# Reordering the opening of a fused cross-attention and MLP block: loads, first scores, key copies, and the prologue's normalisation

## The chip, the core and the metric

The kernel runs on one core of one Trainium2 chip. The metric is the device time of one execution in microseconds. Engines are named as the profile names them: PE (TensorE), DVE (VectorE), ACT (ScalarE), POOL (GpSimd) and SP (SyncE, which here issues nearly all DMAs).

## What is computed

One block of cross-attention followed by an MLP, for B = 16 batches of N = 256 rows with C = 128 channels, a context of M = 64 rows for each batch, H = 16 heads of D = 8, all in float32:

```python
xq  = layer_norm(x, qn_w, qn_b);  ctx = layer_norm(context, cn_w, cn_b)
q   = (xq @ q_w).reshape(B, N, H, D)
kv  = (ctx @ kv_w).reshape(B, M, 2, H, D);  k, v = kv[:, :, 0], kv[:, :, 1]
attn = einsum('bnhd,bmhd->bhnm', q, k) * D ** -0.5
attn = softmax(where(xa_mask[:, None], -finfo.max, attn), axis=-1)
x = x + einsum('bhnm,bmhd->bnhd', attn, v).reshape(B, N, C) @ proj_w + proj_b
h = layer_norm(x, n2_w, n2_b)
out = x + gelu(h @ fc1_w + fc1_b, approximate=False) @ fc2_w + fc2_b
```

## The kernel before

Every engine has its own hand-written instruction list, and semaphores join them. There are three parts.

**Prologue.** The rows lie on 128 partitions: the context in NC = 8 tiles `cs`, x in NT = 32 tiles `xs`, loaded in three groups (tiles 0 to 7, 8 to 15, 16 to 31; semaphores `ld_x[0..2]`). SP issues the loads in the order of lines 249 to 259: `ident_m`, `cs`, first group of x, `vec`, `ident`, the mask twice (`mkw`, `mktw`), the first half of the weights `w`, second group of x, second half of `w`, third group of x. POOL issues four more (lines 344 to 347: `row`, `hsel`, `vsel`, `rsel`). DVE takes the statistics of the context (line 698) and calls `variance`; ACT takes the logarithm and exponential of the variance (`seeds`); DVE refines them (`inverse_std`) and normalises the context, four tiles a call (`context_normalised`, line 711). Ahead of its first `seeds` ACT spreads a 64x64 identity into `km` and `rsel` (line 466, three instructions). PE transposes the context (`context_transposed`) and multiplies it by the key weights (`keys(0)` and `keys(1)`, eight batches each). ACT rounds the keys to the high half of a two-part fp32r number (`k_high`), DVE makes the low half (`k_low`, line 737), and SP copies both into the slot layout `ks` (`key_slots`, line 272). In the same way `normalise` (ACT), `x_transposed` (PE), `x_copied` (ACT), `project_q` (PE), `q_high` (ACT) and `q_low` (DVE, line 743) make the queries of one batch, and SP's `slots(b)` copies them: one DMA to `qm` (line 281) and two to `qs` after the high half, two more to `qs` after the low half (line 284). `values(n)` makes the values of four batches in a PSUM bank, and `v_copied(n)` takes them out.

**Attention loop.** `steps` runs step i = 0 to 14, with 0 and 1 and the last ones written out. In step i PE makes `scores(i, k)` for k = 0 to 3 (the scores that are exponentiated), `scores_for_max(i + 2, k)` (the same scores laid out so that DVE can reduce them over the context, `maxima`, line 751), `max_transposed(i + 1)` (line 962), the projection of the queries of batch i + 3, and the numerator and denominator of batch i - 1. `max_transposed(b)` needs all four `maxima` of b. `scores_for_max(b, 0)` needs `km` of b from POOL and `qm` of b from SP. `scores(b, k)` needs the exponentials of two calls before, as it writes the same bank. Engines take their instructions strictly in the order written: a wait holds all that stands behind it.

**MLP.** Eight chunks of four tiles each, on PE mostly; the change does not touch it.

SP's order in the opening of the loop is written out by hand in lines 288 to 318:

```python
            sp.wait_ge(mask_ready, 1)
            for b in range(2):
                copy_mask(sp, b, b)
            key_slots(0)
            for b in range(2):
                slots(b, b)
```

and it goes on with masks 2 and 3, slots 2, key slots 1, slots 3, mask 4, slots 4, key slots 2, mask 5, slots 5, key slots 3, mask 6, and then a loop of slots and masks.

## Time and profile before

| | us |
|---|---|
| median of 3 runs | 201.88 (200.49 to 203.6) |
| time of the profiled execution | 201.99 |
| span from its first to its last instruction | 200.2 |
| what lies around the span | 1.79 |

Busy time of the engines over the span: PE 173.1 us, DVE 127.1, ACT 120.7, POOL 101.6. The mean granted TensorE clock is 0.982 of full speed. A profile line gives an engine, a line of the kernel, output and input tiles, and either a start time or sums; "<-" behind a duration names what ended the idle time before the instruction.

### The profile page before, as it was taken

The page shows a single profiled execution, that of the slowest core. Times are in us where ns is not written, and L with a number is a line of the kernel's source. Part 1 is how long each engine was busy: PE and PEld are TensorE (multiplying, and loading weights), DVE is VectorE, ACT ScalarE, POOL GpSimd, SP SyncE. Part 2 cuts the span into 40 slices and gives each one's busy share as a digit, 9 for nine tenths or more (in the row PEclk, how much of TensorE's full clock was granted, in tenths as well). Part 3 has the DMA queues.
Part 4 walks back from the last instruction along what each step waited for, and adds up shares of the span by engine and source line. Part 5 has one row for each costly group of instructions (what it writes and reads, how often), then busy time and mean ns, then how long its engine had stood idle before and what let it go on. Part 6 is the DMA issues. An engine that isn't in the chain of part 4 may idle for free.

```text
span 200.2 us, 4514 instructions
## 1 busy us (share of the span) xinstructions
PE 173.1 (86%) x1500; PEld 143.1 (72%) x1500; DVE 127.1 (64%) x350; ACT 120.7 (60%) x245; POOL 101.6 (51%) x86
## 2 busy tenths in 40 slices
PE   0045698979869999999999999889899999999984
PEld 0042478867667788777887778656788998999874
DVE  5589999946535796778867788658497434141111
ACT  6235668767717787777877766734888256336500
POOL 7502299588908777987779777320052022202200
PEclk9999799999969999999999999999999999999999
DMA  4997457565485546444536443000001011001112
GB/s 122 229 412 208 156 182 207 165 183 163 126 237 160 137 132 174 142 134 131 157 133 181 129 137 109 0 0 5 0 0 54 2 52 52 27 25 56 52 44 61
DMA packets 24112, 23.40 MB, mean 117 GB/s; under 512 B 2384, under 2 KB 22992, under 8 KB 23968
## 3 DMA queue, kind: packets, MB, share of 16 engines
q1 hardware_dynamic: 23936, 22.90, 38.5%
q0 software_dynamic: 160, 0.30, 0.9%
q8 instruction: 9, 0.15, 0.3%
q14 instruction: 7, 0.06, 0.1%
HBM read 4.32 MB, written 2.10 MB: 32 GB/s over the span
## 4 chain that ended last, share of the span: by engine, by line
PE 66%; DVE 16%; DMA 6%; SPq 5%; ACT 4%; issue 2%; DVEq 0%; ACTq 0%
PE bank L903 62%; DMA ident<-in_ident 4%; DVE stats L681 3%; DVE mc L751 2%; SPq L272 2%; DMA qm<-qhl 2%; PE bank L1106 2%; PE bank L936 1%; ACT pt L569 1%; SPq L284 1%; DVE allm L668 1%; PE bank L962 1%; DVE cn L711 1%; DVE mean L654 1%; DVE khl L737 1%
## 5 line engine op out<-in xcount | busy, mean ns | idle before, releaser
L751 DVE TENSOR_REDUCE mc<-bank 128x8 f32<-128x512 f32 x64 | 40.8, 680 | 5.2 <-PE bank L903 5.2
L368 POOL TENSOR_TENSOR km<-ks,hsel 32x1024 fp32r<-32x1024 f32 x16 | 30.1, 1883 | 27.5 <-PE bank L903 19.9
L569 ACT ACTIVATE pt<-bank 128x512 f32<-128x512 f32 x64 | 36.6, 598 | 5.5 <-PE bank L903 5.1
L903 PE MATMUL bank<-qs,kbd 128*128 128x256 f32 x128 | 34.7, 299 | 1.8 <-ACT vraw L549 0.6
L625 ACT ACTIVATE pt<-bank,b 128x512 f32<-128x512 f32 x32 | 21.7, 689 | 19.3 <-PE bank L903 19.2
L445 POOL TENSOR_TENSOR cs<-x,row 128x512 f32<-128x512 f32 x8 | 10.3, 1290 | 45.1 <-DVE cn L854 31.7
L903 PE MATMUL bank<-qm,rsel 128*128 128x256 f32 x128 | 32.5, 282 | 0.0
L903 PE MATMUL bank<-km,qm 128*128 128x256 f32 x128 | 28.0, 327 | 3.8 <-DMA qm<-qhl 2.6
L903 PEld LDWEIGHTS bank<-w,pt 128*128 128x128 f32 x256 | 29.7, 192 | 1.6 <-issue 1.0
L376 POOL TENSOR_TENSOR kbd<-ks,hsel 128x1024 fp32r<-128x1024 f32 x16 | 30.1, 1884 | 1.2 <-PE bank L903 1.2
L903 PE MATMUL bank<-w,pt 128*128 128x128 f32 x256 | 29.9, 275 | 0.9 <-DVE cn L854 0.9
L903 PEld LDWEIGHTS bank<-qs,kbd 128*128 128x128 f32 x128 | 24.5, 192 | 3.5 <-ACT pt L569 1.5
L903 PE MATMUL bank<-qs,w1hl 128*128 128x512 f32 x96 | 26.3, 409 | 0.8 <-DVE qs L846 0.8
L903 PEld LDWEIGHTS bank<-qm,rsel 128*128 128x128 f32 x128 | 24.6, 192 | 0.0
L903 PEld LDWEIGHTS bank<-km,qm 128*128 128x128 f32 x128 | 19.6, 196 | 6.2 <-issue 4.9
L903 PEld LDWEIGHTS bank<-qs,w1hl 128*128 128x128 f32 x96 | 16.8, 189 | 4.3 <-DVE qs L846 1.0
L759 DVE TENSOR_TENSOR x<-x,bank 128x256 f32 (+1 forms) x16 | 6.7, 420 | 18.0 <-PE bank L903 18.0
L854 DVE TENSOR_TENSOR cn<-bank,cs 128x512 f32<-128x512 f32 x7 | 4.8, 691 | 20.5 <-PE bank L903 20.5
L903 PE MATMUL bank<-pt,vbd 128*32 128x256 f32 x256 | 17.1, 385 | 0.4 <-DVE on L770 0.4
L903 PE MATMUL bank<-pt,vsel 128*32 128x256 f32 x256 | 16.8, 379 | 0.0
L515 ACT ACTIVATE lnd<-bank 128x256 f32<-128x256 f32 x16 | 6.1, 383 | 16.5 <-PE bank L903 14.5
L491 ACT ACTIVATE xn<-xs,shift,rstd 128x128 f32<-128x128 f32 (+1 forms) x32 | 14.1, 494 | 0.8 <-issue 0.5
(93 smaller groups left out, 269.6 us busy)
## 6 DMA issues: line engine op xcount, KB each, us to landing
qs<-qhl SPq DMA_DIRECT2D x64, 128.0 KB, 2.6
qm<-maskt SPq DMA_DIRECT2D x16, 256.0 KB, 3.3
ks<-khl SPq DMA_DIRECT2D x16, 128.0 KB, 2.8
qm<-qhl SPq DMA_DIRECT2D x16, 128.0 KB, 2.8
out<-cn SPq DMA_DIRECT2D x7, 256.0 KB, 2.3
xs<-in_x SPq DMA_DIRECT2D x2, 512.0 KB, 7.2
xs<-in_x SPq DMA_DIRECT2D x1, 1024.0 KB, 10.9
cs<-in_ctx SPq DMA_DIRECT2D x1, 512.0 KB, 3.7
```

Of the source, the lines that this page charges most:

```text
L368: nc.gpsimd.tensor_tensor(km[par][0:R, :, :, :], ks[0:R, :, ds(M * b, M)].bitcast(F32).unsqueeze(2).to_broadcast([R, G, HG, M]), hsel[0:R, ...
L376: nc.gpsimd.tensor_tensor(kbd[par][:, :, :, :], ks[:, :, ds(M * b, M)].bitcast(F32).unsqueeze(2).to_broadcast([P, G, HG, M]), hsel[:, :].u ...
L445: nc.gpsimd.tensor_tensor(x1b[par][:, :, :], x1[:, ds(CH * j, CH), :], row[:, 1:2, :].to_broadcast([P, CH, C]), ALU.add).then_inc(x1b_done, 1)
L491: last = nc.scalar.activation(xn[par][:, t, :], xs[:, ds(TB * b + t, 1), :].squeeze(1), ACT.Identity, bias=shift[:, ds(NC + TB * b + t, 1) ...
L515: nc.scalar.activation(lnd[:, :], nd[:, N:2 * N], ACT.Ln).then_inc(ln_done, 1)
L569: nc.scalar.activation(pt[par][:, 2 * k:2 * k + 2, :], t_bank[k % 2][:, :].rearrange("p (j n) -> p j n", j=2), ACT.Exp, scale=SCALE).then_ ...
L625: nc.scalar.activation(gl[par][:, k, :], s_bank[k][:, :], ACT.Gelu, bias=b1[:, k:k + 1])\
L681: last = nc.vector.bn_stats(stats[:, NC + t, :], xs[:, t, :])
L751: nc.vector.tensor_reduce(mc[par][:, t, RX + 8 * half:RX + 8 * half + 8], s_bank[k][:, :].rearrange("p (h m) -> p h m", m=M), AX.X, ALU.ma ...
L759: nc.vector.tensor_tensor(x1[:, ds(TB * b, TB), :], x1[:, ds(TB * b, TB), :], pj[:, 0:N].rearrange("p (t c) -> p t c", t=TB), ALU.subtract ...
L854: nc.vector.tensor_tensor(yo[par][:, :, :], t_bank[par][:, :].rearrange("p (t c) -> p t c", t=CH), x1b[par][:, :, :], ALU.add).then_inc(y_ ...
L903: return nc.tensor.matmul(o, lhsT, rhs, start=start, stop=stop, **kw)
```

## The change

Loads. `ident`, `vec`, `hsel` and `vsel` become one tensor `consts` (128 x 206 float32, 105 KB) with one load and one semaphore `ld_v`; `ident_m` is gone, ACT takes the 64x64 identity out of `ident` and so waits for `ld_v`. The order is now context, consts, first half of the weights, first group of x, masks, and the rest as before; `row` comes last, from SP, already broadcast. x is laid out in memory by group, so that each group is one contiguous piece. POOL issues only `rsel`, after its memsets and `ld_x[0]`.

Prologue. ACT copies the transposed context before it converts the mask, makes the key high half before the seeds of x, and handles the second half of the context later. DVE normalises the second half of the context after the first `k_low`. PE makes `keys(1)` after `x_transposed(1)`. The fc1 bias products move from step 0 into the prologue.

First scores. Batch 3's queries are made at the head of step 0 and their low half is taken between `maxima(1, 1)` and `maxima(1, 2)`; `scores_for_max(2, 0)` and `(2, 1)` stand ahead of `max_transposed(1)`. `values(2)` and `values(3)` move to the end of step 0 and into step 1, in the bank `od`.

Copies. SP copies the high half of the first keys before the masks, `slots(3)` before the second key group, and the last half of the keys in four DMAs of double width (`key_half`), two after slots 4 and two after slots 5. POOL makes `kbd` of batch 3 before `km` of batch 4 and the low half of the MLP weights later. SP's loop is unrolled.

```diff
-            sp.dma_start(ident_m[RM:P, :], ident_m_in).then_inc(ld_i, 16)
             sp.dma_start(cs[:, :, :], ctx_in).then_inc(ld_c, 16)
-            sp.dma_start(xs[:, 0:XC[1], :], x[:, 0:XC[1], :]).then_inc(ld_x[0], 16)
-            sp.dma_start(vec[:, :], vecs).then_inc(ld_v, 16)
-            sp.dma_start(ident[:, :], ident_in).then_inc(ld_v, 16)
+            sp.dma_start(consts[:, :], consts_in).then_inc(ld_v, 16)
+            sp.dma_start(w[:, 0:W1], weights[:, 0:W1]).then_inc(ld_w, 16)
+            sp.dma_start(xs[:, 0:XC[1], :], x_group(0)).then_inc(ld_x[0], 16)
             sp.dma_start(mkw[:, :, :], mask).then_inc(ld_k, 16)
             sp.dma_start(mktw[:, :], mask_t).then_inc(ld_t, 16)
-            sp.dma_start(w[:, 0:W1], weights[:, 0:W1]).then_inc(ld_w, 16)
...
+            key_slots(0, (0,))
             sp.wait_ge(mask_ready, 1)
             for b in range(2):
                 copy_mask(sp, b, b)
-            key_slots(0)
+            key_slots(0, (1,))
             for b in range(2):
                 slots(b, b)
             for b in range(2, 4):
                 copy_mask(sp, b, b)
-            slots(2, 2)
+                slots(b, b)
             key_slots(1)
-            slots(3, 3)
...
+            for b in range(4, B):
+                next_mask(b, b % 4)
+                slots(b, b % 4)
+                if b < 6:
+                    key_half(b - 4)
...
@@ gpsimd
+                if slots_first:
+                    k_slots(b, par)
+                    pool.wait_ge(ks_loaded[1], 64)
+                    k_for_max(b + 1, 1 - par)
+                    return
...
@@ scalar
-            act.wait_ge(ld_i, 16)
+            act.wait_ge(ld_v, 16)
...
             seeds(0, 0, NC)
+            act.wait_ge(ct_tr, 1)
+            context_copied(0, 0, ct_ready)
             act.wait_ge(ld_t, 16)
...
-            act.wait_ge(ct_tr, 1)
-            context_copied(0, 0, ct_ready)
-            seeds(1, NC, XC[1])
             act.wait_ge(wready, 3)
             k_high(0)
-            act.wait_ge(ct_tr, 2)
-            context_copied(1, 0, ct_ready)
+            seeds(1, NC, XC[1])
             act.wait_ge(scales_ready, 1)
             normalise(0, 0)
             x_copied(0)
+            normalise(1, 1)
             q_high(0, 0)
-            normalise(1, 1)
+            act.wait_ge(ct_tr, 2)
+            context_copied(1, 0, ct_ready)
+            x_copied(1)
             k_high(1)
-            x_copied(1)
             q_high(1, 1)
...
@@ vector
             variance(stats, NC, XC[1])
-            context_normalised(1)
...
+            k_low(0)
+            context_normalised(1)
...
+            nc.vector.tensor_tensor(b1[:, :], od[:, 384:384 + KH], vec[:, 6:6 + KH], ALU.add).then_inc(b1_done, 1)
             link(x_stats(24, NT))
             q_low(2, 0)
             for k in range(4):
                 maxima(1, k, 1)
+                if k == 1:
+                    q_low(3, 1)
             variance(stats, N0, NS - N0)
...
@@ tensor
             keys(0)
-            context_transposed(1)
             x_transposed(0, 0)
             pe.wait_ge(wready, 2)
             project_q(0)
-            keys(1)
-            pe.wait_ge(bv_copied, 1)
-            mm(od[:, 0:C], fold[:, 1, :], w[:, WP:WP + C], True, True).then_inc(pb_mm, 1)
+            context_transposed(1)
             pe.wait_ge(qlo_done, 1)
             x_transposed(1, 1)
+            keys(1)
             project_q(1)
...
+                if early:
+                    pe.wait_ge(mct_done, 1)
+                    x_transposed(3, 1)
                 for k in range(2):
                     if has(i):
                         scores(i, k, turn)
-                if isinstance(i, int) and i == 1:
+                if early:
+                    project_q(3)
+                    for k in range(2):
+                        scores_for_max(2, k, ahead)
 
                     pe.wait_ge(qlo_done, 4)
                 if has(i + 1):
                     max_transposed(i + 1, 1 - par)
```

## Rows read from the trace of the kernel before

**Rows 1.** The page: the span, and the shares of the chain that ended last.

```profile
span 200.2 us, 4514 instructions
PE 66%; DVE 16%; DMA 6%; SPq 5%; ACT 4%; issue 2%; DVEq 0%; ACTq 0%
```

**Rows 2.** Busy time by stretch: stretch and its length, then PE, PEld, DVE, ACT, POOL, clock, DMA.

```profile
12.50:26.00 13.50, 9.82 (x29) 5.85 (x30) 13.09 (x52) 6.97 (x14) 3.30 (x3) 0.87 0.71 228
26.00:33.00 7.00, 6.56 (x55) 6.27 (x54) 6.97 (x22) 5.58 (x13) 7.00 (x5) 1.00 0.63 182
57.00:60.00 3.00, 2.95 (x14) 2.96 (x15) 1.29 (x2) 0.42 (x2) 0.00 (x0) 0.50 0.69 219
57.00:155.00 98.00, 95.88 (x941) 77.04 (x942) 71.56 (x182) 69.37 (x149) 59.83 (x48) 0.98 0.36 104
```

**Rows 3.** Timeline of 0 to 16 us: start, duration, engine, line, operation.

```profile
0.90 0.61 SPq L249 DMA_DIRECT2D ident_m<-in_ident_m  x1
1.56 0.56 SPq L250 DMA_DIRECT2D cs<-in_ctx  x1
3.03 2.00 ACT L466 ACTIVATE km<-ident_m 64x1024 fp32r<-64x1024 f32 x2 [0.98 <-DMA ident_m<-in_ident_m]
3.12 1.45 SPq L253 DMA_DIRECT2D ident<-in_ident  x1
4.93 1.04 ACT L466 ACTIVATE rsel<-ident_m 64x1024 fp32r<-64x1024 f32 x1
11.65 1.12 DVE L711 TENSOR_SCALAR cn<-cs,mean,rstd 128x128 f32<-128x128 f32 x4
```

**Rows 4.** DMA issues: KB each, median us from issue to landing.

```profile
qm<-qhl SPq DMA_DIRECT2D x16, 128.0 KB, 2.8
cs<-in_ctx SPq DMA_DIRECT2D x1, 512.0 KB, 3.7
ident<-in_ident SPq DMA_DIRECT2D x1, 64.0 KB, 7.5
ident_m<-in_ident_m SPq DMA_DIRECT2D x1, 16.0 KB, 2.1
```

**Rows 5.** Timeline of 16 to 34 us.

```profile
22.04 1.52 PE L903 MATMUL bank<-ct,wk 128*128 128x512 f32 x2
28.70 1.06 PE L903 MATMUL bank<-wv,ct 128*128 128x128 f32 x8
31.19 0.42 DVE L743 TENSOR_TENSOR qhl<-bank,qhl 128x256 fp32r<-128x256 f32 x1
31.53 2.47 DVE L751 TENSOR_REDUCE mc<-bank 128x8 f32<-128x512 f32 x4
```

**Rows 6.** Timeline of 33 to 66 us.

```profile
34.94 0.38 PE L962 MATMUL bank<-ident,mc 128*128 128x128 f32 x2
39.35 0.36 PE L903 MATMUL bank<-qs,kbd 128*128 128x256 f32 x1
40.38 0.38 PE L962 MATMUL bank<-ident,mc 128*128 128x128 f32 x2
41.80 0.47 PE L903 MATMUL bank<-km,qm 128*128 128x256 f32 x2 [1.04 <-issue]
46.40 0.39 PE L903 MATMUL bank<-qs,kbd 128*128 128x256 f32 x1
48.09 4.12 SPq L272 DMA_DIRECT2D ks<-khl  x4
52.96 0.61 SPq L281 DMA_DIRECT2D qm<-qhl  x1
53.07 0.37 PE L903 MATMUL bank<-qs,kbd 128*128 128x256 f32 x1
57.05 1.22 PE L903 MATMUL bank<-km,qm 128*128 128x256 f32 x4 [2.58 <-DMA qm<-qhl]
63.43 0.37 PE L903 MATMUL bank<-qs,kbd 128*128 128x256 f32 x1
```

More of the change, by code:

```diff
@@ L63, in ds, with xattn_block @@
     return bass.ds(start, size)
-def xattn_block(nc, x, ctx_in, mask, mask_t, weights, vecs, rows, ident_in, hsel_in, vsel_in,
-                rsel_in, ident_m_in, out):
+def xattn_block(nc, x, ctx_in, mask, mask_t, weights, consts_in, rows, rsel_in, out):
     stack = ExitStack()
@@ L465, in _ @@
                           rsel[RM:P, :, :].rearrange("p j (e m) -> p (j e) m", m=M)):
-                last = nc.scalar.activation(every, ident_m[RM:P, :].unsqueeze(1).to_broadcast([M, H, M]), ACT.Copy)
+                last = nc.scalar.activation(every, ident[RM:P, RM:P].unsqueeze(1).to_broadcast([M, H, M]), ACT.Copy)
             last.then_inc(ident_spread, 1)
@@ L1063, in step @@
                     max_transposed(i + 1, 1 - par)
-                for k in range(2):
-                    if has(i + 2):
-                        scores_for_max(i + 2, k, ahead)
+                if not early:
+                    for k in range(2):
+                        if has(i + 2):
+                            scores_for_max(i + 2, k, ahead)
                 if has(i):
                     scores(i, 2, turn)
-                if has(i + 3):
+                if has(i + 3) and not early:
                     pe.wait_ge(mct_done, i + 2)
                     x_transposed(i + 3, 1 - par)
+                if isinstance(i, int) and i == 1:
+                    values(3)
                 if has(i + 2):
@@ L1076, in step @@
                     scores(i, 3, turn)
-                if has(i + 3):
+                if has(i + 3) and not early:
                     project_q(i + 3)
@@ L1177, in _, with by_group @@
             chunk_steps(pe, mlp, 1)
+def by_group(tiles):
+    return np.concatenate([tiles[:, XC[n]:XC[n + 1], :].reshape(-1) for n in range(3)])
 def slot_row(p):
```

184 lines of the change are left out of this document (94 added, 90 removed).

## The prediction
> **What bounds the kernel now.** The page comes first: the chain that ended last lies on PE for 66% and on DVE for 16% of the span [rows 1]. The busy times by stretch say where each holds. From 57 us on PE is busy 95.88 of 98.00 us, so nothing that only shifts work there can pay. In 12.5 to 26 us DVE is busy 13.09 of 13.50 us and in 26 to 33 us 6.97 of 7.00, while PE has gaps [rows 2]. So the prologue is one DVE list without holes, and the change can gain in it only by starting that list earlier, as DVE's work itself stays the same.
>
> The timeline then gives two landmarks. DVE's list begins at 11.65 us with the first `context_normalised` (call it t0) [rows 3], and `q_low(2)`, behind which the first attention step is released, ends at 31.19 + 0.42 = 31.61 us (call it Q) [rows 5]. Between them lie 19.96 us of DVE work.
>
> After Q, PE is to be watched. Steps 1 to 4 begin at 39.35, 46.40, 53.07 and 63.43 us [rows 6]: distances of 7.05, 6.67 and 10.36 us. Two holes stand out: 1.04 us ahead of the product at 41.80, and 2.58 us ahead of the one at 57.05, which waits for `qm` of batch 5 [rows 6]. That copy was issued only at 52.96 us, as SP had been issuing four key copies for 4.12 us from 48.09 on [rows 6]; a copy takes 2.8 us to land [rows 4]. Behind the second hole the clock is granted at 0.50 in 57 to 60 us, which is the 1.2 GHz level [rows 2]; 2.9 us at half rate cost about 1.45 us. An undisturbed step 3 would then take 1.40 (53.07 to 54.47) + 6.38 (57.05 to 63.43) - 1.45 = 6.33 us.
>
> **Term 1: when DVE's list starts.** Before, t0 waits for `ident`, issued at 3.12 us and 7.5 us on its way [rows 3, 4]. Now `consts` is the second load. `ident_m`, alone at the front, took 2.1 us and `cs` 3.7 us [rows 4]. `cs` is now issued at 0.90 instead of 1.56, so it lands near 4.6 us. The 105 KB of `consts` stand right behind it; 1.6 us for the 512 KB of `cs` above the 2.1 us of a tiny load make 0.3 us for them, so 4.9 us. I take 5.3, as the weights and x are already in flight. The bounds are 4.7 (just behind `cs`) and 9.0 (issued at 1.5 and as slow as `ident`). The Trainium skill, DMA: Bandwidth & Descriptors, section Anatomy of one DMA, has a load cost about 2.0 us and its bytes over 436 GB/s. By that 105 KB alone would be 2.24 us and `consts` would land right with `cs`; `ident_m` at 2.1 us agrees, `ident` with 7.5 us for 64 KB does not, so queueing decides.
>
> But `ident_m` is gone, and ACT's three spreading instructions (2.00 + 1.04 us, [rows 3]) now wait for `consts` ahead of `seeds(0)`. They were hidden behind the loads; here they are on the path. Behind them come 0.45 us of seeds and 0.7 us of `inverse_std` (estimates from their spans in this list). So t0 = 5.3 + 3.05 + 0.45 + 0.7 = 9.5 us, 2.15 us earlier.
>
> **Term 2: new holes in DVE's list.** (a) `seeds(1)` stands behind `k_high(0)` on ACT. The first keys are ready at t0 + 5.1, `k_high` ends at t0 + 5.8, the seeds at 6.3; DVE arrives at t0 + 5.7: hole 0.6 us. (b) `keys(1)` now stands behind `x_transposed(1)`, which waits for `q_low(0)`. From the end of `q_low(0)` it takes 0.45 us of transposes, 1.52 us of `keys(1)` [rows 5] and 0.7 us of `k_high(1)` until `k_low(1)` can start, 2.7 us; DVE has 1.36 us of statistics to do meanwhile: hole 1.35 us. At full clock `keys(1)` could be 0.7 us shorter, so the hole lies between 0.6 and 1.9. (c) the fc1 bias adds 0.15 us. So Q' = 9.5 + 19.96 + 0.6 + 1.35 + 0.15 = 31.55 us, practically where Q was. Two of the 2.15 us gained by the loads are given back by the new order.
>
> The first maximum scores wait for `k_low(1)` as before; `km(0)` comes 2 us earlier, since the key copies follow `k_low(0)`, which moves from 20.6 to about 17.7 us. SP's and POOL's copies are no longer late there. `rsel` from POOL at about 9 us has more than 10 us of slack. The fc1 products and `values(0)`, `(1)` on PE lie beside DVE's maxima.
>
> **Term 3: step 0.** After Q', PE transposes the maxima of batch 0 (0.4), ACT copies them (0.4), PE transposes batch 3's x (0.4), ACT copies it, PE makes `scores(0, 0)` and `(0, 1)` (0.95) and projects (0.6), ACT rounds (0.4), DVE takes `q_low(3)` (0.4): with the semaphore hops this ends at Q' + 3.6. DVE has done two of four maxima by Q' + 1.25 and stands 1.95 us in front of `q_low(3)`. Queued behind it are `maxima(1, 2)` and `(1, 3)`, 1.25 us (2.47 us for four, [rows 5]), and for them waits `max_transposed(1)`, now at Q' + 4.9 against 34.94 - 31.61 = 3.33 before [rows 6]. PE idles about 1.7 us. Then 0.38 of transposes, two scores, two maximum scores and `values(2)` (1.06 us, [rows 5]) take 2.75 us: step 1 starts at Q' + 7.65, before at Q + 7.74. The later transposes are paid for by what has left step 0: `values(3)` (1.06) and the fc1 products.
>
> **Term 4: step 1.** DVE goes on with the variance (1.3), `late_start` (1.25) and four maxima (2.5), so those of batch 2 end at Q' + 10.0. PE has made two scores by Q' + 8.6 and waits 1.4 us for them. The rest of the step took 46.40 - 40.38 = 6.02 us, of which 1.04 was the hole at 41.80 [rows 6]; that hole goes, as `qm(3)` is issued near Q' + 3.2 by SP (slots 3 ahead of the key group) and needed at Q' + 10.3. With `values(3)` added: 10.05 + 6.02 - 1.04 + 1.06 = Q' + 16.1 for step 2, 47.65 us, against 46.40 before. Here the new order is 1.25 us behind.
>
> **Term 5: steps 2 and 3.** Step 2 takes 6.67 us as before: 54.3 us. Step 3 needs `qm(5)` 1.4 us into it, at 55.7. SP now has two key copies between slots 4 and slots 5 where it had four: slots 4 end near 49.4, the copies near 50.7 to 52, the mask near 52, and `qm(5)` goes out when `q_high(5)` is made, 4.3 us into step 2, at 52.0; it lands near 55.0. It is in time by 0.7 us, and by the slower bounds (two wide copies 2.6 us, landing 3.9 us) late by up to 0.7. So step 3 takes 6.33 us and step 4 starts at 60.65 us, against 63.43: 2.8 us earlier. What follows is bound by PE and moves as a whole. SP's unrolled loop does nothing there, as SP idles in each step.
>
> **Sum.** 201.99 (profiled execution) - 2.8 = 199.2 us. The profiled execution lies 0.1 above the median of 201.88, so I predict 199.1 us.
>
> **Rivals.**
> A, as above: 199.1, own range 198.0 to 200.5. Chance 0.50.
> B, the holes in DVE's list do not open: `consts` lands at 4.7 (0.6), `keys(1)` runs at full clock (0.7), ACT is free for `seeds(1)` (0.6), and the waits in steps 0 and 1 are shorter by 0.5. Then 2.4 us more are gained: 196.7. For it speaks that DVE's list was full before, so every earlier release counts; against it that PE was at half rate whenever it had stood idle in the prologue. Chance 0.25.
> C, the clock falls again: the 1.7 us and 1.4 us in which PE idles in steps 0 and 1 lie between the 1.04 us that left the clock alone and the 2.58 us that ended in 0.50 [rows 2, 6]. Each fall costs 1.45 us: 200.5 with one, 202.0 with two. The Trainium skill, TensorE: Matmul & The Clock Gate, section Part 1, has idle time throttle the array to half and activity release it; the row at 57 to 60 us agrees. Chance 0.14.
> D, slower than before: `consts` is as slow as `ident` was. ACT's spreading makes t0 = landing + 4.2, so from a landing of 8.1 us on the kernel gains nothing, and at 9.0 it takes 202.8 us. For it speaks that all small loads of before landed late; against it that they stood behind the 512 KB of x, which now come later. Chance 0.07.
> What is left, 0.04, is slower by over 2%, by something the trace does not show.
>
> **How the numbers follow.** The range takes in A and B and most of C: 195.9 to 201.8. 2% of the median is 4.0 us, about what a measurement of this kernel can tell from no change, so faster means under 197.8: B and little of A, 0.29. Within 2%: 0.66. Slower: 0.05.
>
> **What would show it.** In the new profile: `consts` landing at 5.3 and t0 at 9.5 (term 1); DVE idle ahead of `k_low(1)` (term 2) and 2 us ahead of `q_low(3)` (term 3); step 2 starting about 1 us later than before (term 4); no wait for `qm` in step 3 and no half clock there (term 5). The prediction is wrong if t0 moves without Q' standing still, or if another copy on SP's queue is late in steps 2 to 4.

## The result: slower by 5.3%, and where the time went

| | before | after |
|---|---|---|
| median, us | 201.19 (200.26 to 203.6, 4 runs) | 211.63 (210.9 to 211.93, 4 runs) |
| ratio, 95% interval | | 1.053 [1.0463, 1.0597] |
| profiled execution, span, us | 201.99, 200.2 | 211.43, 209.6 |
| mean granted clock | 0.982 | 0.975 |

Medians, here and below, are of all executions; ratios leave out those that took over 1.5% more than the fastest of their kernel.

The forecast was 199.1 us with 0.05 on slower. The page of the kernel after, first its span, then the shares of the chain that ended last, then DMA issues (KB each, median us from issue to landing):

```profile
span 209.6 us, 4480 instructions
...
PE 66%; DVE 18%; ACT 6%; DMA 6%; issue 2%; ACTq 0%; DVEq 0%
...
qm<-qhl SPq DMA_DIRECT2D x16, 128.0 KB, 3.0
...
ks<-khl SPq DMA_DIRECT2D x4, 256.0 KB, 4.6
```

The shares hardly differ from [rows 1]: a lost stretch that is waited out does not show in averages. The timeline of the kernel after does show it. Its columns are those of [rows 3]; lines of several engines stand together in order of time:

```profile
4.99 2.00 ACT L481 ACTIVATE km<-consts 64x1024 fp32r<-64x1024 f32 x2 [2.95 <-DMA consts<-in_consts]
...
9.20 1.12 DVE L729 TENSOR_SCALAR cn<-cs,mean,rstd 128x128 f32<-128x128 f32 x4
...
15.54 0.17 DVE L681 SCALAR_TENSOR_TENSOR sa<-var,rseed 128x8 f32<-128x8 f32 x1 [1.43 <-ACT rseed L489]
...
24.93 0.75 DVE L751 SCALAR_TENSOR_TENSOR khl<-bank,fcol,khl 128x512 fp32r<-128x512 f32 x1 [1.86 <-ACT khl L499]
...
31.41 0.42 DVE L762 TENSOR_TENSOR qhl<-bank,qhl 128x256 fp32r<-128x256 f32 x1
...
35.06 0.42 DVE L762 TENSOR_TENSOR qhl<-bank,qhl 128x256 fp32r<-128x256 f32 x1 [2.04 <-ACT qhl L521]
...
36.83 0.41 PE L981 MATMUL bank<-consts,mc 128*128 128x128 f32 x2 [1.75 <-DVE mc L770]
...
38.49 1.91 POOL L372 TENSOR_TENSOR km<-ks,consts 32x1024 fp32r<-32x1024 f32 x1 [4.73 <-PE bank L918]
38.74 1.76 DVE L681 SCALAR_TENSOR_TENSOR sa<-var,rseed 128x24 f32<-128x24 f32 x1 [0.53 <-ACT rseed L489]
39.30 0.37 PE L918 MATMUL bank<-qs,kbd 128*128 128x256 f32 x1
40.37 1.90 POOL L380 TENSOR_TENSOR kbd<-ks,consts 128x1024 fp32r<-128x1024 f32 x1
40.54 2.46 DVE L682 TENSOR_TENSOR sq<-sa,rseed 128x24 f32<-128x24 f32 x1
42.24 0.63 POOL L401 TENSOR_TENSOR vbd<-vraw,consts 128x256 f32<-128x256 f32 x1
42.83 0.75 POOL L366 TENSOR_TENSOR x<-xs,pb 128x256 f32<-128x256 f32 x1
43.03 0.59 DVE L683 SCALAR_TENSOR_TENSOR rstd<-sq,rseed 128x24 f32<-128x24 f32 x1
43.55 1.25 POOL L425 TENSOR_TENSOR w1hl<-w,w1hl 128x512 fp32r<-128x512 f32 x1
43.66 1.19 DVE L692 TENSOR_TENSOR rstd<-rstd,allm 128x24 f32<-128x24 f32 x1
44.88 0.18 DVE L693 TENSOR_TENSOR shift<-mean,rstd 128x24 f32<-128x24 f32 x1
...
47.13 0.69 PE L981 MATMUL bank<-consts,mc 128*128 128x128 f32 x2 [6.65 <-DVE mc L770]
...
55.24 0.38 PE L918 MATMUL bank<-qs,kbd 128*128 128x256 f32 x1
...
60.02 0.56 SPq L290 DMA_DIRECT2D qm<-qhl  x1
...
61.98 0.36 PE L918 MATMUL bank<-qs,kbd 128*128 128x256 f32 x1
...
65.84 1.01 PE L918 MATMUL bank<-km,qm 128*128 128x256 f32 x4 [2.44 <-DMA qm<-qhl]
...
72.46 0.36 PE L918 MATMUL bank<-qs,kbd 128*128 128x256 f32 x1
```

Busy time by stretch of the kernel after, with the columns of [rows 2]:

```profile
46.00:52.00 6.00, 4.87 (x23) 4.87 (x24) 2.37 (x4) 2.83 (x7) 0.00 (x0) 0.50 0.00 0
...
60.00:66.00 6.00, 3.56 (x47) 2.48 (x40) 3.07 (x8) 3.14 (x7) 4.16 (x4) 1.00 1.12 187
66.00:69.00 3.00, 3.00 (x16) 3.00 (x16) 1.69 (x3) 0.83 (x2) 0.00 (x0) 0.52 1.08 232
```

The steps tell the rest by subtraction from [rows 6]. Step 1 starts at 39.30 against 39.35: nothing is lost yet. Step 2 starts at 55.24 against 46.40, 8.84 us later, so step 1 holds nearly the whole loss. Steps 3 and 4 stand 8.91 and 9.03 us behind, and the end 9.4.

In step 1 PE stands 6.65 us ahead of `max_transposed(2)` and then works at half clock until 52. What it waits for is `maxima(2, 0..3)`, queued on DVE behind `late_start`, and `late_start` is where the eye should rest. Its instructions on 24 columns, which take 0.18 us where nothing is in their way (44.88), take 1.76, 2.46, 0.59 and 1.19 us. Each of these four ends at most 0.15 us behind the end of one of POOL's instructions: at 40.50 (POOL's ends at 40.40), 43.00 (42.87), 43.62 (43.58) and 44.85 (44.80). The second, of 2.46 us, sat out two of them, `kbd` and `vbd`. The six took from 38.74 to 45.28, 6.54 us; before, they took 1.27 us, from 36.65 on, and POOL's `km` began only behind them. Timeline of the kernel before:

```profile
37.74 0.18 DVE L676 TENSOR_TENSOR shift<-allm,shift 128x24 f32<-128x24 f32 x1
...
38.11 1.88 POOL L368 TENSOR_TENSOR km<-ks,hsel 32x1024 fp32r<-32x1024 f32 x1 [2.27 <-PE bank L903]
```

### The profile page after: what moved, and what is told of

Read it like the earlier page. It is cut to its first block, busy times and chain, and to the rows that moved or that the text cites. A ratio compares the mean times of both kernels' runs of the same rounds, so it can differ in the third digit from the quotient of the medians.

```text
span 209.6 us, 4480 instructions
## 1 busy us (share of the span) xinstructions
PE 177.1 (84%) x1500; PEld 146.3 (70%) x1500; DVE 132.5 (63%) x350; ACT 120.9 (58%) x245; POOL 100.1 (48%) x83
## 4 chain that ended last, share of the span: by engine, by line
PE 66%; DVE 18%; ACT 6%; DMA 6%; issue 2%; ACTq 0%; DVEq 0%
PE bank L918 60%; DMA qm<-qhl 6%; DVE mc L770 2%; PE bank L955 2%; ACT pt L581 2%; DVE stats L699 2%; PE bank L981 2%; PE bank L1133 2%; DVE sq L682 1%; DVE km L707 1%; DVE sa L681 1%; DVE cn L729 1%; DVE allm L686 1%; DVE qhl L762 1%; ACT qhl L521 1%
## 5 line engine op out<-in xcount | busy, mean ns | idle before, releaser
L372 POOL TENSOR_TENSOR km<-ks,consts 32x1024 fp32r<-32x1024 f32 x16 | 30.5, 1906 | 33.6 <-PE bank L918 22.8
L918 PE MATMUL bank<-qs,kbd 128*128 128x256 f32 x128 | 35.4, 304 | 0.9 <-DVE x L778 0.5
L380 POOL TENSOR_TENSOR kbd<-ks,consts 128x1024 fp32r<-128x1024 f32 x16 | 30.5, 1907 | 9.4 <-PE bank L918 9.4
L918 PE MATMUL bank<-qm,rsel 128*128 128x256 f32 x128 | 33.3, 287 | 0.0
L918 PEld LDWEIGHTS bank<-qs,kbd 128*128 128x128 f32 x128 | 25.2, 197 | 2.2 <-ACT pt L581 1.0
L918 PEld LDWEIGHTS bank<-qm,rsel 128*128 128x128 f32 x128 | 25.2, 197 | 0.0
L918 PEld LDWEIGHTS bank<-km,qm 128*128 128x128 f32 x128 | 20.1, 200 | 4.7 <-issue 3.5
L918 PE MATMUL bank<-pt,consts 128*32 128x256 f32 x256 | 16.8, 379 | 0.0
```

The lines of the kernel that those rows point to most:

```text
L372: nc.gpsimd.tensor_tensor(km[par][0:R, :, :, :], ks[0:R, :, ds(M * b, M)].bitcast(F32).unsqueeze(2).to_broadcast([R, G, HG, M]), hsel[0:R, ...
L380: nc.gpsimd.tensor_tensor(kbd[par][:, :, :, :], ks[:, :, ds(M * b, M)].bitcast(F32).unsqueeze(2).to_broadcast([P, G, HG, M]), hsel[:, :].u ...
L918: return nc.tensor.matmul(o, lhsT, rhs, start=start, stop=stop, **kw)
```

## The experiments

Each kernel was timed beside runs of the kernel before on the same chip, and comparisons go by the ratio to it. "After" is the changed kernel. Line numbers shift a little between kernels.

| run | built on | us (runs) | ratio, 95% interval |
|---|---|---|---|
| e1 POOL waits | after | 203.09 (4) | 1.0145 [1.0093, 1.0197] |
| e2 operand in PSUM | after | 203.82 (4) | 1.0169 [1.0116, 1.0222] |
| e3 variance in DVE's hole | after | 202.67 (4) | 1.0112 [1.0063, 1.0161] |
| e4 old step 0 | after | 201.65 (10) | 1.0049 [1.0017, 1.0082] |
| e5 key copies two steps later | e3 | 204.14 (4) | 1.0117 [1.0035, 1.0198] |
| e6 key copies spread | e3 | 201.66 (10) | 0.9987 [0.9945, 1.0030] |
| e7 key copies spread | before | 200.56 (10) | 0.9961 [0.9923, 0.9998] |
| e8 old prologue too | e4 | 201.20 (10) | 0.9995 [0.9950, 1.0040] |
| e9 `late_start` behind maxima | before | 203.89 (4) | 1.0135 [1.0068, 1.0203] |
| e10 new loads alone | before | 201.34 (12) | 1.0011 [0.9971, 1.0052] |
| e11 key copies spread too | e10 | 200.53 (12) | 0.9965 [0.9926, 1.0004] |
| e12 fc1 products later | e8 | 203.04 (13) | 1.0097 [1.0059, 1.0134] |
| e13 POOL waits too | e11 | 199.94 (12) | 0.9926 [0.9888, 0.9963] |
| e14 spread, POOL waits | e12 | 201.82 (12) | 0.9950 [0.9892, 1.0008] |
| e15 POOL waits | before | 202.03 (12) | 1.0047 [1.0010, 1.0083] |
| e16 slots 3 ahead of keys | e13 | 198.56 (6) | 0.9847 [0.9797, 0.9897] |

### e1, e2, e3: three ways to part DVE from POOL

The theory: `late_start` is slow because each of its instructions reads two tensors from SBUF while POOL reads SBUF too. e1 holds POOL back, on the changed kernel:

```diff
             project_bias(0)
+            pool.wait_ge(scales_ready, 2)
             prepare(2, 0)
```

> The changed kernel (211.6 us), with one wait added: POOL stands before its km of batch 3 until DVE has finished late_start (scales_ready at 2). Theory: in the changed kernel late_start took 6.4 us instead of 1.3, because its DVE instructions, each with two operands in SBUF, ran at the same time as POOL's tensor_tensor instructions and each stood until one of POOL's had ended. Then here late_start takes 1.3 us, the 6.65 us hole of PE in step 1 falls to 1 to 2 us, the clock does not fall there, and the time is 203 to 205 us. Rival 1 (DVE is late because of q_low(3) being taken early, not because of POOL): late_start ends near 40 us only if the order itself is harmless, so the hole stays and the time stays at 211 to 212 us. Rival 2 (POOL's km of batch 3 is what PE needs, so holding it back moves the hole): the hole stays above 4 us, waiting for km.

e2 leaves every order alone and takes one of the two inputs of each instruction out of SBUF: ACT writes the seeds into a free part of a PSUM bank, and `late_start` is written in seven instructions, each with one input there:

```diff
-                        seeds(2, N0, NS - N0)
+                        seeds(2, N0, NS - N0, misc[:, 256:256 + NS - N0])
...
-                inverse_std(2, N0, NS - N0)
-                x_scales(XC[1], NT)
+                link(nc.vector.scalar_tensor_tensor(sa[:, c], var[:, c], -0.5, seed, ALU.mult, ALU.mult))
+                link(nc.vector.tensor_tensor(sq[:, c], sa[:, c], seed, ALU.mult))
...
```

> The changed kernel, with POOL and every order untouched: only late_start is written otherwise, so that each of its DVE instructions has one operand in PSUM and one in SBUF (ACT writes the seed into free columns of the bank misc; seven instructions instead of six). Theory of two SBUF operands against a POOL instruction that reads SBUF: they no longer wait for POOL, late_start takes 1.4 to 1.8 us although it overlaps POOL's km and kbd as before, and the time is 203 to 205.5 us. Rival (any DVE instruction is slowed while POOL works, or the slow instructions wait for something else, such as ACT's seeds or a semaphore): late_start stays at 5 to 6.5 us and the time at 211 to 212 us.

e3 moves the work to where POOL has none. The variance goes into DVE's 2 us hole ahead of `q_low(3)`, the seeds right behind `q_high(3)`, and `late_start` ahead of the maxima of batch 2:

```diff
                 if k == 1:
+                    variance(stats, N0, NS - N0)
                     q_low(3, 1)
-            variance(stats, N0, NS - N0)
```

> The changed kernel, with the variance of the last 24 tiles moved into DVE's 2 us hole ahead of q_low(3), the seeds made by ACT right after q_high(3), and late_start directly behind maxima(1, 3). POOL is untouched. Theory (overlap with POOL): late_start now ends by 38.2 us, before POOL's km starts at about 38.3, so it takes 1.3 us; maxima of batch 2 end near 40.5 instead of 47.1; PE has no hole over 1.5 us in step 1 and step 2 starts near 47 us instead of 55.2; time 202.5 to 204.5 us, the wait for qm of batch 5 in step 3 possibly still there. Rival (the early q_low(3) and its 2 us hole are the loss): only the 1.2 us of variance are saved, 210 us.

All three came out in the range expected. They take 3.6 to 4.2 points off the ratio of 1.053, some 7.3 to 8.4 us. Timeline of e1, DVE's first and last instruction of `late_start`, POOL's `km`, and PE's first wait in step 1:

```profile
38.73 0.18 DVE L682 SCALAR_TENSOR_TENSOR sa<-var,rseed 128x24 f32<-128x24 f32 x1 [0.53 <-ACT rseed L490]
...
39.81 0.18 DVE L695 TENSOR_TENSOR shift<-allm,shift 128x24 f32<-128x24 f32 x1
...
40.08 1.90 POOL L372 TENSOR_TENSOR km<-ks,consts 32x1024 fp32r<-32x1024 f32 x1 [6.37 <-PE bank L919]
...
41.85 0.44 PE L982 MATMUL bank<-consts,mc 128*128 128x128 f32 x2 [1.38 <-DVE mc L771]
```

`late_start` begins at the same moment as in the changed kernel (38.74) and ends 5.3 us earlier. PE's wait is 1.38 us, where my term 4 had 1.4. (A part of the hole moved, as rival 2 had it: in step 2 PE stands 1.40 us for POOL's `km`, at 50.35.) e1 alone would leave open whether POOL's instructions or something else that they bring slows DVE, as they moved as a whole. e2 settles that. Timeline of e2:

```profile
39.55 1.91 POOL L372 TENSOR_TENSOR km<-ks,consts 32x1024 fp32r<-32x1024 f32 x1 [5.58 <-PE bank L927]
39.77 0.18 DVE L829 SCALAR_TENSOR_TENSOR sa<-var,bank 128x24 f32<-128x24 f32 x1 [0.51 <-ACT bank L489]
...
40.95 0.18 DVE L835 TENSOR_TENSOR shift<-allm,bank 128x24 f32<-128x24 f32 x1
```

All seven lie inside POOL's `km` and take 0.18 or 0.19 us each. So for these instructions it is the second SBUF input that is shut out, not DVE as such, and the order and the semaphores ahead of them play no part. The Trainium skill, SBUF — State Buffer, section Who interferes with whom, has this rule: a VectorE instruction with two SBUF inputs contends with a GpSimd instruction that reads SBUF, and the one that comes second is blocked for the whole of the other. The rows agree: 1.76 us with two inputs and 0.18 us with one of them in PSUM, and in the changed kernel each held instruction ended just behind one of POOL's. Two inputs are not the only case, though: a TENSOR_SCALAR with one input, in SBUF, was held by POOL as well (term 4 below has the row).

### e9, e10: the same in the kernel before

If that is the cause, the unchanged kernel must be open to it as well. e9 only moves `late_start` behind `maxima(2, 3)` there, into POOL's instructions:

```diff
                     if has(i + 2):
                         maxima(i + 2, k, par)
-                    if isinstance(i, int) and i == 0 and k == 0:
-                        late_start()
                     if k == 2 and has(i + 3):
                         q_low(i + 3, 1 - par)
+                    if isinstance(i, int) and i == 0 and k == 3:
+                        late_start()
```

> The kernel before (201 us), with one thing changed on DVE: late_start behind maxima(2, 3) instead of behind maxima(2, 0), so that it starts near 40.1 us, where POOL's kbd of batch 2 (39.96 to 41.84), vbd and project_bias (to 43.24) run, instead of at 36.65 us, where POOL idles. Nothing of the change is in it. Theory (a DVE instruction with two operands in SBUF stands until the running POOL instruction has ended): its first three instructions end one each with kbd, vbd and the bias, late_start takes 3 to 4 us instead of 1.3, the maxima of batch 3 and x of batch 4 are 1.5 to 2 us late, 202.5 to 204 us. Rival (overlap with POOL costs nothing in this kernel, what was slow belongs to the new order): 1.3 us, and the time stays at 201.

Timeline of e9:

```profile
37.95 1.88 POOL L368 TENSOR_TENSOR km<-ks,hsel 32x1024 fp32r<-32x1024 f32 x1 [2.27 <-PE bank L903]
38.76 0.42 DVE L743 TENSOR_TENSOR qhl<-bank,qhl 128x256 fp32r<-128x256 f32 x1 [1.01 <-ACT qhl L506]
...
39.80 1.89 POOL L376 TENSOR_TENSOR kbd<-ks,hsel 128x1024 fp32r<-128x1024 f32 x1
39.97 1.77 DVE L664 TENSOR_TENSOR sq<-sa,rseed 128x24 f32<-128x24 f32 x1
```

`late_start` took 3.8 us and the kernel became 1.35% slower, as expected: PE then stood 2.56 us at 44.98 and worked at a clock of 0.50 in 46 to 49 us. The second line is a control within the trace: `q_low(3)` reads one input from a bank and runs at its usual 0.42 us in the middle of POOL's `km`.

e10 gives the kernel before the loads of the change and nothing else (`consts` as one load, the order of the loads, x by groups). It asks what the earlier loads are worth alone:

> The kernel before, with the loads of the change alone: consts as one tensor, the new order of loads on SP, x by group, row from SP, rsel as POOL's only DMA, ACT's identity out of consts. Every other order as before. Theory: DVE's list starts at 9.2 instead of 11.65 us, as in the changed kernel, and as its holes came from the new orders of the prologue, q_low(2) ends near 29.5 us instead of 31.6; PE's later part follows by about 2 us, less what the chain of key copies and km takes back (k_low(0) to the first maximum scores was 6 us before): 199 to 200 us. Rival (PE or POOL holds the first scores, so DVE's start is worth nothing): 201 us, with DVE idle ahead of maxima(0, 0).

I had expected 199 to 200 us; the ratio is 1.001. Its `q_low(2)` ends at 30.33 us (29.5 expected), 1.3 us earlier than before, and the first two `max_transposed` start 1.2 us earlier. The gain is gone at the third. Timeline of e10:

```profile
36.71 0.18 DVE L677 TENSOR_TENSOR shift<-mean,rstd 128x24 f32<-128x24 f32 x1
36.84 1.91 POOL L370 TENSOR_TENSOR km<-ks,consts 32x1024 fp32r<-32x1024 f32 x1 [2.30 <-PE bank L905]
36.92 1.93 DVE L678 TENSOR_TENSOR shift<-allm,shift 128x24 f32<-128x24 f32 x1
...
41.13 0.41 PE L964 MATMUL bank<-consts,mc 128*128 128x128 f32 x2 [1.83 <-DVE mc L753]
```

Five of the six instructions got through. The sixth began 0.08 us behind POOL's `km` and lost all of it; behind PE's wait of 1.83 us the clock was 0.50 in 43 to 45 us. In the kernel before, the last of the six begins at 37.74 and `km` at 38.11: it was 0.37 us ahead, a margin that no row of busy time shows.

### e4, e8, e12: is the new order itself a gain?

e4 puts the order of step 0 back on PE, ACT and DVE and keeps the loads, the prologue, the late values and the copies. Of its edit, a part of PE's:

```diff
-                if early:
-                    pe.wait_ge(mct_done, 1)
-                    x_transposed(3, 1)
                 for k in range(2):
                     if has(i):
                         scores(i, k, turn)
-                if early:
-                    project_q(3)
```

e8 puts the prologue's orders back as well. Of its edit, a part of DVE's:

```diff
+            context_normalised(1)
             v.wait_ge(ld_k, 16)
...
-            k_low(0)
-            context_normalised(1)
```

> The changed kernel with the order of step 0 as it was before on PE, ACT and DVE (q_low(3) behind maxima(2, 2), max_transposed(1) ahead of scores_for_max(2, 0), batch 3's queries in the middle of step 0), but with the new loads, the new prologue, values(2) and values(3) late and the new order of copies. Theory: late_start runs near 36.5 to 38 us, while POOL idles, and takes 1.3 us; PE has no 6.65 us hole; time 200 to 204 us. It also prices loads and prologue together: by my forecast they moved the first scores by nothing, so if qm of batch 5 is in time the result is near 198 to 199, and if it is late as before, 201. Rival (loads, prologue or copies hold a loss of their own): 205 us or more.

> The kernel with the old step 0 (201.65 us), and the prologue's orders put back too, on PE (keys(1) right behind project_q(0)), ACT (mask first, seeds of x ahead of k_high(0), k_high(1) ahead of x_copied(1)) and DVE (context_normalised(1) ahead of the masks, k_low(0) behind the value weights). Left of the change are the loads, the late values(2) and (3) and the copies. Theory: in the changed kernel DVE's list started 2.45 us earlier (9.20 against 11.65 us) and lost this in two holes, 1.43 us ahead of inverse_std and 1.86 us ahead of k_low(1). With the old orders the holes close, q_low(2) ends near 29.5 us instead of 31.8 and the time is about 2 us lower: 199.5 us. Rival (the loads are what opens the holes, as ACT's spreading of the identity now comes late): q_low(2) stays near 31.5 us and the time at 201.5.

e4 is faster than e1 to e3 by 0.6 to 1.2 points of the ratio (against e3 the intervals overlap). PE's waits in step 0 and 1 go (1.75 and 1.38 us in e1), and others come: 1.23 us at 41.90 and 1.76 us for `qm(5)`. So the new step 0 shows no gain, collision or not.

e8's expectation missed. DVE's list did get shorter: its `q_low(1)` ended at 25.39 us against 27.17 in the changed kernel, so the new order of the prologue had cost 1.8 us, near the 1.95 us of term 2. But DVE then stood 1.72 us ahead of the first maxima, as PE still had the fc1 products and a fold to make, and made them at half rate (1.71 us, then 2.05 us for the first eight maximum scores; 1.11 and 1.20 us in the changed kernel). `q_low(2)` ended at 31.87 us, no earlier than in the changed kernel (31.83). e12 moves those products behind the scores:

```diff
             project_q(1)
-            pe.wait_ge(bv_copied, 1)
-            fc1_biases()
-            mm(od[:, 0:C], fold[:, 1, :], w[:, WP:WP + C], True, True).then_inc(pb_mm, 1)
...
             for k in range(4):
                 scores_for_max(0, k, 0)
+            pe.wait_ge(bv_copied, 1)
+            fc1_biases()
```

> The kernel with the old step 0 and the old prologue orders (201.2 us), and the fc1 bias products and the projection of the value bias moved on PE from ahead of scores_for_max(0, 0) to behind scores_for_max(0, 3). In that kernel DVE had q_low(1) done at 25.4 us, 1.8 us earlier than in the changed kernel, and then stood 1.72 us in front of maxima(0, 0): PE made these small products from 24.31 to 26.3 us at 1.2 GHz, and the scores behind them. Theory (PE's list holds the first scores): they now start at 24.6 us, when km(0) is made, DVE's 1.72 us hole closes by 1.5 us, and the time falls by 1 to 1.5 us to about 200. Rival (km of batch 0 from POOL, 22.68 us plus 1.9, and PE's half rate hold the scores anyway): no change.

The expectation missed: the ratio rose from 0.9995 (e8) to 1.0097. The profiled execution took 199.96 us and had the first maximum scores at 24.86 and `q_low(2)` at 30.13. But thirteen executions lay between 199.96 and 204.26 with a median of 203.04: the one whose trace is there is their fastest, and says little of the others. e14, below, was to tell why.

### e5, e6, e7, e11: the late `qm(5)`

In e3 the hole of step 1 is gone and the one of step 3 is left. The theory: `qm(5)` is late because two wide key copies (512 KB), the mask and four copies of queries fill the DMA engines; not because SP issues it late. e5 moves the key copies two steps on:

```diff
-                if b < 6:
-                    key_half(b - 4)
+                if 6 <= b < 8:
+                    key_half(b - 6)
```

e6 puts one behind each of slots 4 to 7 instead. e7 spreads the narrow ones of the kernel before in the same way, two behind each, and e11 those of e10:

```diff
+            for b in range(4, B):
+                next_mask(b, b % 4)
+                slots(b, b % 4)
+                if b < 8:
+                    key_part(2 + (b - 4) // 2, b % 2)
```

> The kernel with the variance in DVE's hole (202.7 us), and SP's four wide key copies two steps later: behind slots 6 and slots 7 instead of slots 4 and slots 5. In it qm of batch 5 was issued at 51.89 us, straight behind q_high(5), and took 5.44 us to land, while the 16 DMA engines were busy all the time (share 0.96 to 1.16 from 48 to 58 us). Theory (the wait is DMA throughput: two key copies, one mask and four qs copies queue ahead of it): qm(5) lands in 2.8 to 3.5 us, the 2.3 us hole at 57.56 and the half clock behind it go; but 0.5 MB more per step now falls on slots 6 and 7, so a hole of up to the same size can come in steps 4 and 5: 199 us if it doesn't, 202.5 if it does. Rival (qm(5) is late by when it is issued, that is by q_high(5) on ACT): the hole stays at step 3.

> The same kernel (202.7 us), with the four wide key copies spread: one behind each of slots 4, 5, 6 and 7. Theory of throughput: a step's copies are then 256 KB of keys, 256 KB of mask, 128 KB of qm and 512 KB of qs; at the 180 to 200 GB/s that the engines moved when busy this fits into a step of 6.35 us, so no step has a hole over 0.5 us: 198.5 to 199.5 us. Rival (it is not the volume but that any key copy stands just ahead of qm): the hole stays above 1.5 us, perhaps in more steps.

> The kernel before (201 us), with one thing changed: SP's eight narrow key copies for batches 8 to 15 go out two a step behind slots 4 to 7 instead of four a step behind slots 4 and 5 (SP's loop is unrolled for that). The 2.58 us wait for qm(5) at 57.05 and the half clock behind it (1.45 us) should go: 197 to 198 us by either theory (issue time of SP, or volume). If it stays over 200, the wait has another cause, such as q_high(5).

> The same with the eight key copies for batches 8 to 15 two a step behind slots 4 to 7. Spreading alone took 0.4% off the kernel before. If loads and spreading are independent: 198 to 199.5 us, the best of all. If the copies' throughput is the bound in steps 2 and 3 and an earlier start only makes them queue longer: 200 to 201 us, with the wait for qm(5) grown by what the loads gained.

Timeline of e3, the copy and the product that waits for it:

```profile
51.89 0.56 SPq L290 DMA_DIRECT2D qm<-qhl  x1
...
57.56 0.62 PE L918 MATMUL bank<-km,qm 128*128 128x256 f32 x3 [2.30 <-DMA qm<-qhl]
```

And the stretch of it by busy time, with the columns of [rows 2]:

```profile
52.00:57.00 5.00, 3.26 (x42) 2.26 (x34) 2.96 (x8) 3.00 (x7) 4.02 (x4) 1.00 1.11 181
```

It was issued at 51.89, where I had said 52.0, and landed 5.4 us later, at a DMA share above 1. In e5 step 3 takes 6.33 us, without a hole, and a wait of 2.88 us for `qm` stands at 71.42, two steps on, with a clock of 0.50 behind it: the hole goes where the key copies go, and the ratio stays that of e3. In e6 it becomes two, of 0.66 and 0.84 us, and the clock stays at 1.00. That took 1.25 points off the ratio, though 201.66 us is above the 198.5 to 199.5 us expected. In the kernel before (e7) the same edit leaves waits of 1.30 and 0.47 us in place of 2.58 us and half a clock, and gives 0.4%; I had expected 197 to 198 us. In e11 the collision still costs its wait of 1.83 us, ahead of 40.06, and its ratio of 0.9965 is that of e7: the new loads add nothing here.

### e13, e15, e16: putting the useful parts together

e13 is e11 with POOL's wait of e1, e15 the control: that wait alone on the kernel before. e16 takes one more part of the change, `slots(3, 3)` ahead of the second group of key copies:

```diff
             slots(2, 2)
-            key_slots(1)
             slots(3, 3)
+            key_slots(1)
```

> The kernel before with the new loads and the key copies spread (200.5 us), and POOL's km of batch 3 held until late_start is done. In that kernel DVE's list ran 1.9 us ahead, but PE stood 1.83 us in front of the transposes of batch 2's maxima, as with the new loads alone, where the last instruction of late_start (36.92 us) began 0.08 us behind POOL's km (36.84) and took 1.93 us instead of 0.18. Theory (this is what took back the loads' gain): the hole falls to under 0.4 us, km starts 0.3 us later, and the time is 198.5 to 199.2 us. Rival (the gain is lost in the DMA copies of steps 2 and 3 whatever happens before): the hole goes but the waits for qm grow by as much, 200 to 200.8 us.

> Control: the kernel before, with POOL's wait for late_start alone. In its profile late_start ended at 37.92 us and km began at 38.11, so no collision in that execution. If the theory holds the wait costs nothing: 201 us; and if some of its executions collide, their times (up to 203.6) go and the spread shrinks. A change of over 1 us either way would say that the wait itself acts on POOL or PE, and the gains of the runs with it would have to be read less that.

> The fastest kernel so far (new loads, keys spread, POOL waits for late_start: 199.9 us, 0.993 of before), with one more part of the change: SP's slots(3) ahead of key_slots(1). In that kernel PE stood 2.04 us ahead of the product at 40.59 us, and SP had issued the four key copies from 32.24 and qm of batch 3 only at 36.43 us, although its queries were ready earlier or about then. Theory (qm(3) is late because of SP's queue): the hole falls below 1 us and the time to 198.5 to 199.2 us. Rival (qm(3) goes out at 36.4 us because q_high(3) is made only then): the hole stays, no change, 199.5 to 200.3 us.

e13's 199.94 us is above the 198.5 to 199.2 us expected. In it `late_start` runs clean from 34.60 to 35.86 and `max_transposed(2)` starts at 38.14, 2.2 us earlier than before. A wait of 2.04 us stands right behind it, at 40.59. `qm(3)` had been issued at 36.43, behind four key copies. Timeline of e13:

```profile
36.43 0.56 SPq L286 DMA_DIRECT2D qm<-qhl  x1
...
40.59 1.19 PE L904 MATMUL bank<-km,qm 128*128 128x256 f32 x4 [2.04 <-issue]
```

e16 turns their order round. Timeline of e16:

```profile
37.00 0.56 SPq L286 DMA_DIRECT2D qm<-qhl  x1
...
40.06 0.71 PE L904 MATMUL bank<-km,qm 128*128 128x256 f32 x4 [0.95 <-issue]
40.19 2.54 SPq L277 DMA_DIRECT2D ks<-khl  x4
```

The wait fell to 0.95 us, although the copy went out 0.57 us later: what stands ahead of it in the queue counts, not only when it is issued. The profile names only "issue", but the DMA view has `qm(3)` land 4.1 us behind its issue in e13 and 3.0 us in e16, each time just ahead of the product. The product itself starts only 0.5 us earlier. The larger part of the gain is that the clock does not fall: in 40 to 43.4 us it is 0.50 in e13 and 1.00 in e16. The three executions of e13 with a mean clock of 0.998 or more took 198.5 to 199.1 us, as e16's six did (198.1 to 199.2, clock 0.999 or 1.00). With 198.56 us, 1.5% below the kernel before, e16 has the lowest ratio of all and beats both kernels; its interval just touches that of e13. The control e15 costs 0.5%, so POOL's wait is no gain in itself. It can pay only where DVE's list would otherwise be late.

### e14: what scatters e12

e14 gives e12 the spread copies and POOL's wait. If its scatter came from the collision, it had to go:

> The kernel with the old step 0, old prologue orders and the fc1 products behind the first scores, plus the spread key copies and POOL's wait for late_start. Without these two it gave 203.0 us as a median, while its profiled execution took 199.96: executions of one kernel fell apart by 4 us, and in the profiled one late_start ended at 35.98 us, only 0.2 us ahead of POOL's km. Theory (a near miss in the profiled execution and a collision in the others): with POOL held back the executions lie within 2 us of one another and the median is 198 to 199.5 us. Rival (the spread of times comes from TensorE's clock or the loads): median stays over 201.5 us and the executions still lie 3 to 4 us apart.

It stayed: 198.8 to 202.63 us over all twelve, and still 2.8 us over those that the ratio counts. So the collision is not its cause. The two traces suggest another, which is not shown. Up to `max_transposed(0)` e12 and e14 have the same work on PE, and it starts at 30.39 in e12 and 33.29 in e14. The value products take 1.06 and 1.05 us in e12 and 1.92 and 1.80 in e14, eight fc1 products 0.95 and 1.71 us. The granted clock of 26 to 33 us is 1.00 in e12 and 0.55 in e14. One and the same order thus loses 2.9 us when PE gets its lower level (1.2 GHz) in the prologue. But these are single executions of two kernels, and within one kernel the mean granted clock does not sort them: at 1.00 e14 has executions of 199.1 and of 202.6 us. Why PE is at its lower level in one trace and not in the other stays open too: both have a wait of 1.2 to 1.3 us just ahead (1.16 and 1.28 us for `km`).

## Why the prediction was wrong, by its own steps

**Term 1 (when DVE's list starts): right, with a second path as long.** `consts` was there at 4.99 us (5.3), ACT's spreading took 3.0 us as taken over from [rows 3], and t0 was 9.20 (9.5). But behind the spreading ACT still stood 0.18 us for DVE's variance, which ended a run of DVE work from 1.06 us on. By this trace an earlier `consts` would have gained nothing, so the 0.6 us that rival B counted on it were not there. The load was 3.6 us on its way, not the 2.24 us worked out from the Trainium skill; the section cited there states its rule for DMAs that GpSimd issues, and SP issues this one.

**Term 2 (holes in DVE's list): right in place, each too small.** They were 1.43 and 1.86 us (0.6 and 1.35), and the rows name ACT's seeds and `k_high` behind them, as said. The first ends 6.34 us behind t0 (6.3); it is longer because DVE came 0.8 us sooner. The list taken over from the kernel before held 0.8 us that were no work: its `mean<-mean` at 15.25 took 0.94 us beside a POOL instruction, and 0.17 us in the changed kernel. The second is longer mostly because `keys(1)` took 1.92 us (1.52). As t0 was 0.3 us early and the second hole 0.5 us too long, Q' came out at 31.83 us (31.55); a part of that agreement is luck.

**Term 3 (step 0): right.** DVE stood 2.04 us ahead of `q_low(3)` (1.95), PE 1.75 us (1.7), and step 1 began at 39.30 (Q' + 7.65 = 39.2 us). Up to here the mechanisms were those of the sum.

**Term 4 (step 1): this step failed.** The sum put `late_start` down with 1.25 us, "DVE goes on with the variance (1.3), `late_start` (1.25) and four maxima (2.5)". It measured 6.54 us. The 1.25 was read from where the six instructions stood before, and there POOL happened to be idle for 2.27 us. What the new order does, and I did not ask, is to move them to 38.74, behind the very products that release POOL's `km` (38.49). From there PE restarts at 47.13 instead of 41.60: 5.5 us. PE then had stood 6.65 us, and the stretch from there to step 2 took 8.11 us instead of 6.05, with a clock of 0.50 in 46 to 52 us: 2.1 us more. Together that is 7.6 us, the miss of step 2 (55.24 against 47.65). e1, e2 and e3 show the cause by taking it away in three ways, e9 by making it in the other kernel. In e1 step 2 begins at 47.53: with `late_start` parted from POOL the rest of the term holds.

The trace of the kernel before had the signs already. Its timeline, in step 0:

```profile
34.39 0.75 POOL L392 TENSOR_TENSOR vbd<-vraw,vsel 128x256 f32<-128x256 f32 x1
34.57 0.60 DVE L654 TENSOR_SCALAR mean<-mean 128x24 f32<-128x24 f32 x1
```

The DVE instruction takes 0.18 us where POOL is idle, and has one input; it ended 0.03 us behind POOL's. Two more of the variance were held, and its seven instructions took 2.17 us there against 1.01 us in the changed kernel, where POOL stands idle beside them. The price of meeting POOL could be read before the change was made.

**Term 5 (steps 2 and 3): the issue was right, the landing wrong.** Step 2 took 6.74 us (6.65). `qm(5)` went out 4.8 us into it (4.3). "It lands near 55.0", 3.0 us later, was the median of [rows 4]; even the slow bound was 3.9. It landed after 5.4 to 5.6 us. Here 512 KB of key copies and the 256 KB of a mask went out just ahead. I had costed them on SP, as issue time only, and not on the DMA engines. The kernel before had as many KB ahead of `qm(5)`, but spread over 4.12 us of issue. It issued the copy 0.1 us before step 3 and had it 3.8 us into the step; the changed kernel issued it 2.0 us before step 3 and had it 3.6 us into the step. Step 3 took 10.48 us instead of 6.33: 2.44 us of wait, and most of the other 1.7 from a clock of 0.52 behind it.

The two misses, 7.6 and 4.15 us, make 11.8 us at step 4 (72.46 against 60.65); 0.4 us more come behind it. That turns -2.8 into the +9.4 us measured.

**The rivals.** B fell: DVE's holes opened, wider than said. D fell: `consts` landed early. C, the falling clock, came true as a consequence and not where I had put it: in the changed kernel the wait of 1.75 us left the clock alone, 6.65 us and 2.44 us did not. The length of the wait alone does not decide it: e2's wait of 2.45 us left it at 1.00 (57 to 62 us), while those of 1.83 us in e10 and e11 and of 2.04 us in e13 were followed by 0.50. None of the four held two engines that shut each other out. The timeline of step 1 with POOL's lines in it would have raised the case: of each instruction that is moved, which engine works beside it in the new place, and whether both read SBUF. The rest of 0.04 for "something the trace does not show" was too little for a change that moves work on all five queues.

**And had term 4 been right?** Then e1 to e3 are the answer: 202.7 to 203.8 us, 1.1 to 1.7% above the kernel before and still above my range, as the gain of step 3 was not there either. With the key copies spread (e6) the whole new order stands at 0.9987; the old orders with the new loads, copies spread and POOL held back stand at 0.9926 (e13), and with slots 3 ahead of the keys at 0.9847 (e16). So what seems of use in this change are its loads and SP's order of slots 3 and keys, once DVE and POOL are parted and the copies spread. That is added up from different kernels: the loads alone (e10) and with the copies spread (e11 beside e7) gain nothing, and neither POOL's wait with the copies spread nor the order of slots 3 was run without the new loads. For its new prologue and step 0 no run shows a gain.

## What to carry to other kernels

Before a chain of short VectorE instructions that read SBUF is moved, look at what GpSimd does at the new time: here each link cost up to two GpSimd instructions, and a margin of 0.1 us decided. Look first for instructions of one kind and size that take several times longer beside GpSimd: they give the price. Put one operand into PSUM, choose a hole, or hold GpSimd back by a semaphore, which alone cost 0.5% here. A copy issued earlier behind other large copies need not land earlier; cost large copies on the DMA engines as well as on the queue that issues them, and spread them over the steps. Where executions of one kernel scatter by 2%, a single profile may be that of the fastest.

## What the runs showed of the hardware that was not expected

- The size of the loss where DVE and POOL meet: an instruction of 0.18 us took 1.76 or 1.93 us beside POOL's of 1.9 us, and 2.46 us beside one of 1.90 and the next of 0.63; with one input in PSUM 0.18 us, inside the same POOL instruction. POOL's next instruction got in first four times in the chain: 6.54 us for six. The division of an attention step (`on<-dr,nr`, two inputs, 0.42 us) took 2.16 us at 46.53 in e16, so even the fastest kernel has such a meeting left.
- A TENSOR_SCALAR with one input, in SBUF, was held as well: 0.60 us beside POOL's `vbd` and 0.94 us beside another, both in the kernel before, instead of 0.18 and 0.17 us.
- Copies from SBUF to SBUF at a DMA share above 1 (no free time left on the 16 engines) moved 181 to 232 GB/s, and the landing of a 128 KB copy went from 3.0 (median) to 5.4 us and more.
- In e8 PE's products of the prologue lasted as at half rate (1.86 us for eight value products, 1.06 in the changed kernel) while the granted clock of that stretch reads 1.00. There durations, not the column, tell the level; in e14 the column has it (0.55).
